# A fused attention and FP4 feed-forward layer: the bias row on another queue, reciprocal deviations by pairs, and new instruction orders on every engine

### Which function is being tuned?

```python
def block(x):                                  # x: 8 x 512 x 128, each core one batch element
    x = x + attn(layernorm(x))                 # eps 1e-5
    return x + ffn(layernorm(x))

def attn(x):                                   # 16 heads of 8 channels
    q = gelu(x @ Wq.T + bq) + 0.21
    k = gelu(x @ Wk.T + bk) + 0.21
    v = x @ Wv.T + bv
    z = 1 / (einsum('bhnd,bhd->bhn', q, k.mean(tokens)) + 1e-6)
    kv = einsum('bhnd,bhne->bhde', rope(k), v) / n
    res = einsum('bhnd,bhde->bhne', rope(q), kv) * z + x
    return (res - res.mean(-1)) / sqrt(res.var(-1) + 1e-12) * gamma + beta

def fp4(x):                                    # blocks of 16 along the last axis
    scale = max(abs(block)).clip(1e-12) / 6
    return nearest(block / scale, {0, .5, 1, 1.5, 2, 3, 4, 6}) * scale

def ffn(x):                                    # hidden width 352
    h = silu(fp4(x) @ fp4(w_gate).T) * (fp4(x) @ fp4(w_up).T)
    return fp4(h) @ fp4(w_down).T
```

### What does the change do?

The bias row is loaded from ACT's queue, ahead of the attention weights, instead of SP's behind the inputs and the rope table. The bias matmuls and the opening of the denominators stand before the first turn of the input on PE; the rope tables are turned after the head products. Denominators are opened and closed per pair of tiles, each in its query bank. The epsilon of the attention norm is no longer added by POOL: DVE writes its root into one column of the residual bank, and the sum of squares reads that column too (129 columns). POOL takes powers for two tiles at once, two instructions instead of eight (spread and power for each tile) in the attention norm and two instead of four in the second norm. The table load for Silu moves from behind the third weight widening to just before the first Silu. Some banks change places, and the order of the calls is new on DVE, POOL, ACT and PE.

```diff
@@ -179,16 +179,16 @@
         key_sum_bank = bank[3]
...
         kv_bank = bank[6]
-        den_columns = bank[7][:, 2 * P:2 * P + TILES * HEADS]
+        den_columns = tuple(b[:, 2 * P:2 * P + PAIR * HEADS] for b in query_bank)
         z_bank = (bank[2], bank[7])
-        res_bank = (bank[0], bank[1], bank[2], bank[3])
+        res_bank = (bank[0], bank[1], bank[3], bank[2])
         grid_lane = (bank[4], bank[5])
         scale_lane = (bank[6], bank[7])
         w_lane, x_lane, h_lane = (0, 1, 0), (1, 0), (1, 0, 1, 0)
         gate_bank = (bank[0], bank[1])
-        up_bank = (bank[2], bank[3])
-        down_bank = (bank[0], bank[1], bank[2], bank[3])
-        warm_bank = bank[7]
+        up_bank = (bank[3], bank[2])
+        down_bank = (bank[0], bank[1], bank[3], bank[2])
+        warm_bank = bank[5]
 
 
...
@@ -302,8 +302,6 @@
             for j in range(PAIRS):
                 sp.dma_start(pair(x_in, j), pair(x_rows, j)).then_inc(x_loaded[j], 16)
             sp.dma_start(odd_table, rope_in).then_inc(rope_loaded, 16)
-            sp.wait_ge(bias_rows_zeroed, 1)
-            sp.dma_start(bias_rows[0:1, :], bias_row_in).then_inc(bias_row_loaded, 16)
             for a in range(3):
                 sp.dma_start(w_ffn[:, a], w_ffn_in[:, a]).then_inc(ffn_loaded[a], 16)
             sp.dma_start(rows[:, :], rows_in.partition_broadcast(P)).then_inc(rows_loaded, 16)
...
 
-            def invert_denominators():
-                dve.wait_ge(den_product, 1)
-                nc.vector.reciprocal(flat(z[:, :, :]), den_columns).then_inc(z_done, 1)
+            def invert_denominators(j):
+                dve.wait_ge(den_product, j + 1)
+                nc.vector.reciprocal(flat(pair(z, j)), den_columns[j]).then_inc(z_done, 1)
...
+            def place_eps(t):
+                if t < PAIRS:
+                    dve.wait_ge(k_done, t + 1)
+                    dve.wait_ge(v_done, t + 1)
+                elif t == PAIRS:
+                    dve.wait_ge(k_heads_done, 1)
+                else:
+                    dve.wait_ge(q_z_done, 1)
+                nc.vector.memset(res_bank[t][:, P:P + 1], ATTN_EPS_COLUMN).then_inc(eps_placed, 1)
...
             in_norm(1)
             weight_amax(GATE)
             weight_amax(UP)
+            rope_keys(0)
             weight_amax(DOWN)
+            rope_keys(1)
+            key_heads()
+            place_eps(0)
+            place_eps(1)
             weight_scales()
-            rope_keys(0)
-            key_heads()
-            rope_keys(1)
-            invert_denominators()
+            place_eps(2)
+            invert_denominators(0)
             widen_z(0)
+            mask_heads()
+            invert_denominators(1)
             widen_z(1)
-            mask_heads()
             queries_over_den(0)
             even_queries(0)
             odd_queries(0)
             queries_over_den(1)
+            place_eps(3)
             even_queries(1)
             odd_queries(1)
             times_gamma(0)
             times_gamma(1)
+            add_attention(0)
+            add_attention(1)
             weight_values(GATE)
-            add_attention(0)
+            x1_amax(0)
             times_gamma(2)
-            add_attention(1)
             times_gamma(3)
+            add_attention(2)
+            add_attention(3)
+            x1_ratio(0)
             weight_values(UP)
-            add_attention(2)
-            x1_amax(0)
-            x1_ratio(0)
-            add_attention(3)
+            x1_amax(1)
+            x1_values(0)
             weight_values(DOWN)
-            x1_values(0)
-            x1_amax(1)
             x1_ratio(1)
             hidden(0)
             hidden_amax(0)
             hidden_inverse(0)
+            x1_values(1)
             hidden_ratio(0)
-            x1_values(1)
             hidden(1)
             hidden_amax(1)
             hidden_inverse(1)
             hidden_ratio(1)
-            hidden_values(0)
             hidden(2)
             hidden_amax(2)
             hidden_inverse(2)
+            hidden_values(0)
             hidden_ratio(2)
-            hidden_values(1)
             hidden(3)
             hidden_amax(3)
             hidden_inverse(3)
+            hidden_values(1)
             hidden_ratio(3)
             outputs(0)
+            outputs(1)
             hidden_values(2)
-            outputs(1)
             hidden_values(3)
             outputs(2)
             outputs(3)
...
-            def res_rstds(t):
-                here = slice(t, t + 1)
-                pool.wait_ge(res_var_done, t + 1)
-                nc.gpsimd.tensor_scalar(res_spread[:, here], res_var[:, here], 1.0, EPS_ATTN_LN, ALU.mult, ALU.add
-                                        ).then_inc(res_spread_done, 1)
-                pool.wait_ge(res_spread_done, t + 1)
-                nc.gpsimd.tensor_tensor(res_rstd[:, here], res_spread[:, here], power[:, here], ALU.pow).then_inc(res_rstd_done, 1)
-
-            def x1_rstds(t):
-                here = slice(t, t + 1)
-                pool.wait_ge(x1_var_done, t + 1)
-                nc.gpsimd.tensor_tensor(x1_rstd[:, here], x1_var[:, here], power[:, here], ALU.pow).then_inc(x1_rstd_done, 1)
+            def res_rstds(j):
+                pool.wait_ge(res_var_done, PAIR * (j + 1))
+                nc.gpsimd.tensor_tensor(pair(res_rstd, j), pair(res_var, j), pair(power, j), ALU.pow).then_inc(res_rstd_done, 1)
+
+            def x1_rstds(j):
+                pool.wait_ge(x1_var_done, PAIR * (j + 1))
+                nc.gpsimd.tensor_tensor(pair(x1_rstd, j), pair(x1_var, j), pair(power, j), ALU.pow).then_inc(x1_rstd_done, 1)
...
+            set_power()
+            make_identity()
+            set_pads()
             in_rstds(0)
             in_rstds(1)
...
+            make_centring()
             weight_below()
+            make_head_mask()
             weight_ratio(GATE)
...
             weight_ratio(UP)
+            weight_ratio(DOWN)
             add_beta()
-            weight_ratio(DOWN)
-            for t in range(TILES):
-                res_rstds(t)
+            res_rstds(0)
+            res_rstds(1)
             widen_x1(0)
+            widen_x1(1)
             x1_rstds(0)
+            widen_hidden(0)
             x1_rstds(1)
-            widen_x1(1)
-            x1_rstds(2)
-            x1_rstds(3)
-            for t in range(TILES):
-                widen_hidden(t)
+            widen_hidden(1)
+            widen_hidden(2)
+            widen_hidden(3)
...
-                nc.scalar.activation(unread[:, t, 0:P], res_bank[t][:, 0:P], ACT.Square, scale=1.0 / ROOT_CHANNELS,
+                nc.scalar.activation(unread[:, t, 0:P + 1], res_bank[t][:, 0:P + 1], ACT.Square, scale=1.0 / ROOT_CHANNELS,
...
+            def start_loads():
+                act.wait_ge(bias_rows_zeroed, 1)
+                act.dma_start(bias_rows[0:1, :], bias_row_in).then_inc(bias_row_loaded, 16)
+                act.dma_start(w_kv[:, :], w_kv_in).then_inc(w_kv_loaded, 16)
+                act.dma_start(pack[:, :], pack_in).then_inc(pack_loaded, 16)
+
+            load_gelu()
+            start_loads()
+            keep_xn(0)
             lifts()
-            keep_xn(0)
             keep_xn(1)
             negative_sines()
             keys(0)
+            queries(0)
             keys(1)
             values(0)
-            queries(0)
+            values(1)
             queries(1)
-            values(1)
             widen_weight(GATE)
             widen_weight(UP)
+            widen_weight(DOWN)
             keep_kv()
             weight_square(GATE)
-            widen_weight(DOWN)
-            nc.scalar.activation(table_probe[:, 1:2], power[:, 0:1], ACT.Silu)
             weight_square(UP)
             weight_scale_t(GATE)
             res_variance(0)
             res_variance(1)
-            weight_scale_t(UP)
             res_variance(2)
             res_variance(3)
-            weight_square(DOWN)
             centre_x1(0)
             centre_x1(1)
+            weight_square(DOWN)
+            weight_scale_t(UP)
             weight_scale_t(DOWN)
-            x1_scale_t(0)
-            x1_square(0)
-            x1_variance(0)
             centre_x1(2)
             centre_x1(3)
+            x1_variance(0)
+            x1_square(0)
+            x1_scale_t(0)
             x1_variance(1)
+            load_silu()
+            silu_of(0)
+            x1_square(1)
             x1_scale_t(1)
-            x1_square(1)
             x1_variance(2)
+            silu_of(1)
             x1_variance(3)
-            silu_of(0)
-            silu_of(1)
+            silu_of(2)
             hidden_scale_t(0)
             hidden_square(0)
-            silu_of(2)
+            hidden_square(1)
             hidden_scale_t(1)
-            hidden_square(1)
             silu_of(3)
+            hidden_square(2)
             hidden_scale_t(2)
-            hidden_square(2)
+            hidden_square(3)
             hidden_scale_t(3)
-            hidden_square(3)
...
```

(168 more changed lines are left out.)

### Where does the old version spend its time?

One profiled execution on the slowest core, in us unless ns is written; L12 is line 12 of the kernel. 1 busy time (PEld: TensorE's weight loads), 2 busy tenths in 40 slices (PEclk: granted clock), 3 DMA queues, 4 the chain that ended last, 5 costly groups with the idle time before them and its releaser, 6 DMA issues.

```text
span 52.3 us, 826 instructions; the slowest of 8 cores (49.1 to 52.3 us)
## 1 busy us (share of the span) xinstructions
PE 40.6 (78%) x248; PEld 28.7 (55%) x248; DVE 30.1 (58%) x88; ACT 21.0 (40%) x62; POOL 16.4 (31%) x44
## 2 busy tenths in 40 slices
PE   3990299999999998999533569999389799766920
PEld 1310252578899976999321445565237377745910
DVE  2462787702916299605799264005999998960620
ACT  3920020052791004999850930087064635133000
POOL 3205580199970000004895262007303030300000
PEclk9999999999999999999999655557999999999999
DMA  0377994000000000000000000000000000011011
GB/s 0 113 226 134 292 273 79 0 0 0 0 0 0 0 0 0 0 13 0 6 0 0 0 0 0 0 6 0 0 0 0 0 0 13 0 50 50 0 50 50
DMA packets 2262, 1.77 MB, mean 34 GB/s; under 512 B 209, under 2 KB 2258, under 8 KB 2258
## 3 DMA queue, kind: packets, MB, share of 16 engines
q1 hardware_dynamic: 1970, 1.51, 11.0%
q10 hardware_dynamic: 288, 0.21, 1.3%
HBM read 1.46 MB, written 0.26 MB: 33 GB/s over the span
## 4 chain that ended last, share of the span: by engine, by line
PE 53%; ACT 14%; DVE 7%; POOL 7%; DMA 7%; issue 5%; ACTq 1%; SPq 1%; DVEq 0%
DMA x_in<-in_x 7%; PE bank L805 7%; PE bank L813 5%; POOL res_rstd L560 5%; PE bank L958 5%; PE bank L948 5%; PE bank L986 4%; PE bank L907 4%; PE bank L894 3%; ACT L745 2%; PE bank L839 2%; PE bank L799 2%; ACT h_scale_t L724 2%; PE bank L823 2%; PE bank L901 2%
## 5 line engine op out<-in xcount | busy, mean ns | idle before, releaser
L894 PE MATMUL bank<-floor_row,const-bfloat16-1.0 128*128 128x384 bf16 (+1 forms) x9 | 3.0, 332 | 3.0 <-ACT h_square L720 1.6
L948 PE MATMUL bank<-w_t,xq_t 128*128 128x352 f32 x8 | 4.5, 660 | 0.7 <-DVE xq_t L441 0.7
L448 DVE SCALAR_TENSOR_TENSOR h<-bank,x_rstd,silu 128x352 f32<-128x352 f32 x4 | 2.3, 581 | 4.1 <-ACT silu L715 3.9
L724 ACT ACTIVATE h_scale_t<-bank 128x384 f32<-128x384 f32 x4 | 2.0, 491 | 6.6 <-PE bank L907 6.6
L958 PE MATMUL bank<-w_t,xq_t 128*128 128x352 f32 x8 | 4.3, 625 | 0.0
L590 POOL COPY h_wide<-h_amax 128x352 f32<-128x352 f32 x4 | 1.9, 481 | 7.1 <-DVE h_amax L456 7.1
L351 DVE SCALAR_TENSOR_TENSOR k_rope<-k,rope 128x256 f32<-128x256 f32 x4 | 2.6, 688 | 2.6 <-ACT k L646 2.6
L565 POOL TENSOR_TENSOR x_rstd<-x_var,power 128x1 f32<-128x1 f32 x4 | 2.2, 549 | 5.4 <-ACT unread L700 5.4
L894 PEld LDWEIGHTS bank<-floor_row,const-bfloat16-1.0 128*128 128x128 bf16 x9 | 0.9, 103 | 5.2 <-ACT h_square L720 3.1
L784 PE MATMUL bank<-const-bfloat16-1.0 128*128 128x512 bf16 x7 | 3.1, 627 | 0.8 <-PEq L1100 0.8
L639 ACT COPY xn_t<-bank 128x256 f32<-128x256 f32 x2 | 0.7, 372 | 7.4 <-PE bank L799 7.4
(11 more groups left out here) (131 smaller groups left out, 116.0 us busy)
## 6 DMA issues: line engine op xcount, KB each, us to landing
w_ffn<-in_w_ffn SPq DMA_DIRECT2D x3, 192.0 KB, 4.8
x_in<-in_x SPq DMA_DIRECT2D x2, 128.0 KB, 2.9
rope<-in_rope SPq DMA_DIRECT2D x1, 256.0 KB, 4.5
out<-y SPq DMA_DIRECT2D x4, 64.0 KB, 1.5
w_kv<-in_w_kv ACTq DMA_DIRECT2D x1, 128.0 KB, 3.1
rows<-in_rows SPq DMA_DIRECT2D x1, 128.0 KB, 5.1
pack<-in_pack ACTq DMA_DIRECT2D x1, 80.5 KB, 3.6
bias_rows<-in_bias_row SPq DMA_DIRECT2D x1, 1.0 KB
```

The lines of the kernel that those rows point to most:

```text
L724: nc.scalar.mul(h_scale_t[:, t], scale_lane[h_lane[t]][:, 0:HIDDEN_PAD], 1.0 / FP4_MAX).then_inc(h_scale_t_done, 1)
L894: nc.tensor.matmul(to[:, 0:n], nc.const_aps.tensor(1.0, [P, P], BF16), floor_row[:, 0:n], start=True, stop=False, skip_group_check=True)
L948: nc.tensor.matmul(gate_bank[t % 2][:, 0:HIDDEN], xq_t[:, t, :], w_t[:, GATE, 0:HIDDEN], start=True, stop=True).then_inc(gate_product, 1)
```

### What were the times without the change?

| | before |
|---|---|
| time, median of 2 runs | 54.63 us (54.49 to 54.78) |
| time of the profiled execution | 54.4 us |
| span of the profiled core | 52.3 us (cores 49.1 to 52.3) |
| PE busy | 40.6 us, 78% |
| DVE busy | 30.1 us, 58% |
| ACT busy | 21.0 us, 40% |
| POOL busy | 16.4 us, 31% |
| chain that ended last | PE 53%, ACT 14%, DVE 7%, POOL 7%, DMA 7% |

### What was expected?

PE was taken to bound the front, a serial relay through ACT, POOL and DVE the middle; 1.8 + 0.4 + 1.2 + 0.5 + 1.5 - 1.8 = 3.6 us gained gave 51.0 us, between 49.0 and 53.2 us.

### Did it help?

Run time went down by 20.4%.

The changed kernel takes 42.97 us (median, 42.77 to 43.47), the kernel before 54.51 us in the same comparison (53.68 to 55.40). The ratio is 0.796, 95% interval 0.789 to 0.803: 11.5 us less.

The account below looks back on a forecast made before the run.

Parts of the forecast that it names:

- Bias row and bias matmuls into PE's idle time: Front: bias row issued earlier from ACT lets bias work slide into PE's idle time before the turned input; about 1.8 us gained.
- Rope tables turned later: Front: turning the rope tables (0.87 us) leaves the path to the key sums, partly returns before the even queries; 0.4 us gained.
- Table load off the chain: Middle: the Silu table load (1.28 us on the chain) moves into ACT's idle time behind the first x1 square; 1.2 us gained.
- Paired powers less DVE's new order: Middle: two paired powers cut the queue by over 2 us, DVE's later gammas and additions take most back; 0.5 us gained.
- First Silu earlier: Middle: the first Silu, which waited behind four variances and the second pair, comes earlier against the gate product; 1.5 us gained.
- 1.8 us lost again in the hidden stage: Hidden stage, dense on DVE and PE: 1.8 us of the gains lost again in waits and a clock dip.
- The clock dip kept: PE at half clock from about 31 to 37 us after gaps; the new order still has such gaps, within the 1.8 us loss.
- the rival named: Longer gap before first x1 rounding brings half clock earlier, adding 4 us: 56.4 us; chance 0.04 for slower by over 2%.

### Why was the prediction wrong?

The forecast was 51.0 us in a range of 49.0 to 53.2 us; the kernel takes 42.97 us. The direction was right, but most terms were too small, one was too large and one had the wrong sign. The main cause of the 11.5 us is the new set of instruction orders, in two parts. With the new order up to the residual variances and the old one behind them the kernel took 49.58 us: 4.9 us of gain from the front, 6.6 us from the back.

How much of the back is order and how much TensorE's clock can be read from the first residual variance to the last output. The slowest core of the kernel before needed 26.6 us, with PE partly at 1.2 GHz. With PE's waits filled by matmuls that nobody reads, five cores kept 2.4 GHz there and needed 24.7 to 24.8 us. The changed kernel needs 20.3 us on every core. So 4.4 us are order and up to 1.9 us the clock.

All gains by putting one part back are against the changed kernel's 42.97 us.

- **Bias row and bias matmuls into PE's idle time: forecast 1.8 us.** With these alone put back the kernel took 46.05 us, so they are worth 3.1 us. The mechanism was right, the size was not. In that run the row landed only at 6.8 us from SP's queue, and the four records of the bias matmuls took 3.75 us on the slowest core. They also took 3.4 us on the slowest core of the kernel before, because PE still ran at its 1.2 GHz level there (1061 ns a record, a record being one instruction in the trace; 592 ns on a core at 2.4 GHz). The forecast moved one core's work into one core's gap. The change moves it on all eight: the bias matmuls end at 6.2 to 7.5 us instead of 8.1 to 10.3 us, and the last key-value projection at 9.6 to 10.7 us instead of 10.0 to 13.2 us. They are still on the chain and partly at the slow level (2.8 us on the slowest core), and the denominators, opened ahead of them, take 0.69 us where 0.2 us was counted.
- **Rope tables turned later: forecast 0.4 us.** From the last projection to the key heads the slowest core needed 2.9 us before and 1.4 us after. This 1.5 us also holds the new order around key sums and rotated keys; it was not run alone. The turning did not come back partly, as forecast, but whole: its 0.87 us stand on the chain again, at 16.01 us.
- **Table load off the chain: forecast 1.2 us.** From the centred key-value copy to the first residual variance it was 3.38 us and is 3.04 us: the load left the chain, but only 0.3 us came of it, since the 0.87 us of the rope tables moved into that stretch, and the queries' three operations on DVE and their products end there at nearly the same time. It was not run alone.
- **Paired powers less DVE's new order: forecast 0.5 us.** From the first variance to the first x1 values it is 0.8 us less on the slowest core (6.73 to 5.89 us). Half of that is the clock: five cores of the kernel before needed 6.3 us, so 0.4 us are left. The forecast is near this, but by a sum of parts that no run separates. With the pairs kept and the old orders behind the attention it was 7.4 us on the core that kept its clock. The trace of that run shows why: DVE's first addition waited behind the values of a weight (1.05 us) and ACT's third variance behind a weight scale (1.71 us). So the new orders are worth 1.5 us in this stretch once the front is new. The power of two columns takes 0.69 to 0.71 us, of one 0.55 to 0.69 us. The pairs and the epsilon column by themselves were not tried.
- **First Silu earlier: forecast 1.5 us.** With the Silus alone put back the first hidden product came 2.2 us later on every core, and the last output 2.1 us later. The kernel took 46.61 us, 3.6 us more, as single cores then lost the clock as well. But early Silus alone in the kernel before took 54.80 against 54.52 us: the block maxima of the first hidden tile then waited on POOL behind the last two powers. The Silus' value is there only with POOL's copy and PE's order changed too.
- **1.8 us lost again in the hidden stage: the step that failed outright.** It was a deduction without a row: DVE and PE were taken to be dense there. From the first hidden product to the last output the kernel needed 14.4 us and needs 12.4 us, on every core. With the old loop order alone put back it took 45.02 us, so the loop gives 2.05 us instead of losing any. In the old loop DVE waited for an up product that stood on PE behind a rounding, and that rounding waited for ACT.
- **The clock dip kept: the rival named, and part of the loss assumed.** The forecast read the dip as beginning at about 31 us; in the page the granted clock is down from 28.8 us on. PE's wait in front of the x1 products shrank from 3.5 of 6.6 us to 1.4 of 4.5 us, and the granted clock stayed at 1.00. That is part of the gain and not its main cause: in the kernel with old orders behind the attention, the one core that kept 2.4 GHz was 1.1 to 1.8 us faster than the others behind the first variance, and filling PE's waits in the kernel before took it from 54.52 to 53.75 us only, as three cores then lost the level later.

The parts are not independent. On the core that kept its clock with the old orders behind the attention, they cost 5.6 us: 1.5 us up to the x1 values, 2.0 us to the first hidden product, 2.1 us in the hidden loop. Put back singly, the Silus cost 2.1 us and the loop 2.1 us on every core; the 1.5 us were not tried singly. Of the front's 4.9 us the bias work gives some 3 us, and the rest was not divided by runs.

### What carries over to other kernels?

Where four in-order engines hand tiles to each other, price a reordering as a whole, by the distance from one tile to the next and not by the instruction moved: the same Silu move was worth 2.1 us on every core in one set of orders and nothing in another. In each engine's stream put what other engines wait for (gate and up products, block maxima) ahead of what itself waits for them (roundings, last variances). Issue the small load that opens PE's work first and run that work while the input is still on its way: here it hid part of the work at PE's slow opening level, and the slowest of eight cores gained most.

### What did the runs show of the hardware?

The granted clock in the page does not tell PE's level in the opening. The bias matmuls of the kernel before on core 4 and on core 2 (duration in ns, min/median/max):

```profile
L805 PE MATMUL bank<-bias_rows,ones x4: 1061/1061/1061, 6.6 to 9.2; 128*128 128x512 f32 x4
```

```profile
L805 PE MATMUL bank<-bias_rows,ones x4: 592/592/604, 6.5 to 7.8; 128*128 128x512 f32 x4
```

Both cores' pages show 9 in that stretch, yet the same four records took 3.41 us on core 4's chain and 1.73 us on core 2's, after the same warm-up: a ratio of two, as between the levels of 1.2 and 2.4 GHz. The level came at another time on each core, so the forecast could not take it from one core. The Trainium skill, page "TensorE: Matmul & The Clock Gate", section "What's actually happening", says that the point at which the clock is released varies from run to run; this case's cores agree, with bias matmuls of 1.9 to 3.8 us in one execution of the kernel before. The same section of the Trainium skill also puts the penalty of the start at under 1% of a typical kernel's span; here, between cores of one execution, 1.7 us of 52 us is 3%, so the measurement decides.

A table load cost 1.28 us and nothing around it: in the changed kernel it began at 24.53 us, 0.02 us behind the instruction ahead of it, and the next ACT instruction at 25.82 us. The Trainium skill, page "ScalarE: Activation LUTs", section "What ACT_TABLE_LOAD costs", gives about 1283 ns for the load, which agrees, and about 1380 ns of drain beside it, which this trace does not show.
